# The first bf16 part of queries and keys: cast by GpSimd instead of ScalarE

## The edit

The third step of `save_qk` is gone. In its place the first step of `split_step`, which GpSimd runs (VectorE for the first instance), copies `qk` to the first bf16 part and then waits for that copy before its subtract. The wait for the store of the part buffer's last use moves along. A split now counts four steps on its semaphore and a save two, so the counts change; the third step leaves every list of ScalarE, where nothing else moves.

```diff
@@ split_step @@
             if step == 0:
-                wait(eng, qk_out, 3 * i + 3)
-                wait(eng, split, 3 * i)
+                wait(eng, qk_out, 2 * i + 2)
+                wait(eng, parts_out[r], 16 * turn3(kind, k, off))
+                alone(eng, eng_passed)
+                eng.tensor_copy(part(r, 0), both(qk)).then_inc(split, 1)
+                wait(eng, split, 4 * i + 1)
                 eng.tensor_tensor(both(rest), both(qk), part(r, 0), ALU.subtract).then_inc(split, 1)
             elif step == 1:
-                eng.wait_ge(split, 3 * i + 1)
-                wait(eng, parts_out[r], 16 * turn3(kind, k, off))
+                eng.wait_ge(split, 4 * i + 2)
                 alone(eng, eng_passed)
                 eng.tensor_copy(part(r, 1), both(rest)).then_inc(split, 1)
             else:
-                eng.wait_ge(split, 3 * i + 2)
+                eng.wait_ge(split, 4 * i + 3)
                 eng.tensor_tensor(part(r, 2), both(rest), part(r, 1), ALU.subtract).then_inc(split, 1)
...
@@ store_parts @@
-                wait(sp, split, 3 * i + 3)
+                wait(sp, split, 4 * i + 4)
...
@@ save_qk @@
                 if step == 0:
                     act.wait_ge(qk_ps, i + 1)
-                    wait(act, split, 3 * i - 2)
+                    wait(act, split, 4 * i - 2)
...
-                else:
-                    act.wait_ge(qk_out, 3 * i + 2)
-                    wait(act, parts_out[r], 16 * turn3(kind, k, off))
-                    op = act.activation(part(r, 0), both(qk), ACT.Copy)
                 op.then_inc(qk_out, 1)
...
@@ WORK of ScalarE, as in slot "A" @@
-                      (6, save_qk, "A", 5, 0), (6, save_qk, "A", 5, 1), (7, save_qk, "A", 5, 2), (8, save_v, "B1", 1),
+                      (6, save_qk, "A", 5, 0), (6, save_qk, "A", 5, 1), (8, save_v, "B1", 1),
```

More of the change, by code:

```diff
@@ L604, in _ @@
             start((invert_std, "x", 0), (invert_std, "x", 1))
-            pool.wait_ge(split, 3)
+            pool.wait_ge(split, 4)
             for i in (1, 2):
@@ L670, in read @@
                 i = place(kind, k, off)
-                return {"shift0": (shift_out, 2 * i + 1), "shift1": (shift_out, 2 * i + 2), "project": (qk_out, 3 * i + 2),
+                return {"shift0": (shift_out, 2 * i + 1), "shift1": (shift_out, 2 * i + 2), "project": (qk_out, 2 * i + 2),
                         "turn0": (ctx_done, 4 * i + 2), "turn1": (ctx_done, 4 * i + 4), "route": (route_v, NR * b + 1),
@@ L990, in _ @@
             WORK = {
-                "project A": [(0, save_norm_x, 0), (0, save_qk, "A", 0, 0), (0, save_qk, "A", 0, 1),
-                              (0, save_qk, "A", 0, 2), (0, save_v, "A", 0), (0, save_norm_x, 1),
-                              (0, save_qk, "A", 1, 0), (0, save_qk, "A", 1, 1), (0, save_qk, "A", 1, 2),
+                "project A": [(0, save_norm_x, 0), (0, save_qk, "A", 0, 0), (0, save_qk, "A", 0, 1), (0, save_v, "A", 0), (0, save_norm_x, 1),
+                              (0, save_qk, "A", 1, 0), (0, save_qk, "A", 1, 1),
@@ L994, in _ @@
                               (0, save_v, "A", 1), (0, save_norm_x, 2)],
-                "maxima A0": [(8, save_shift, "A", 0, 0), (8, send_shift, "A", 0, 0), (9, save_qk, "A", 2, 0), (9, save_qk, "A", 2, 1),
-                              (9, save_qk, "A", 2, 2), (11, save_v, "A", 2)],
+                "maxima A0": [(8, save_shift, "A", 0, 0), (8, send_shift, "A", 0, 0), (9, save_qk, "A", 2, 0), (9, save_qk, "A", 2, 1), (11, save_v, "A", 2)],
                 "attend A0": [(2, save_shift, "A", 0, 1), (3, send_shift, "A", 0, 1), (8, save_norm_x, 3), (10, save_heads, "A", 0, 0),
-                              (11, save_shift, "A", 1, 0), (12, send_shift, "A", 1, 0), (14, save_qk, "A", 3, 0), (14, save_qk, "A", 3, 1),
-                              (14, save_qk, "A", 3, 2)],
+                              (11, save_shift, "A", 1, 0), (12, send_shift, "A", 1, 0), (14, save_qk, "A", 3, 0), (14, save_qk, "A", 3, 1)],
@@ L1000, in _ @@
                 "attend A1": [(2, save_shift, "A", 1, 1), (3, send_shift, "A", 1, 1), (2, save_heads, "A", 0, 1), (9, save_v, "A", 3),
                               (11, save_shift, "A", 2, 0), (12, send_shift, "A", 2, 0), (10, save_heads, "A", 1, 0)],
-                "attend A2": [(0, scale_inner, 0), (1, save_norm1, 0), (2, save_heads, "A", 1, 1), (2, save_qk, "B0", 0, 0), (2, save_qk, "B0", 0, 1),
-                              (3, save_qk, "B0", 0, 2), (3, save_shift, "A", 2, 1), (4, send_shift, "A", 2, 1), (9, save_v, "B0", 0), (11, save_shift, "A", 3, 0), (12, send_shift, "A", 3, 0),
-                              (10, save_heads, "A", 2, 0), (13, save_qk, "B1", 0, 0), (13, save_qk, "B1", 0, 1), (13, save_qk, "B1", 0, 2)],
+                "attend A2": [(0, scale_inner, 0), (1, save_norm1, 0), (2, save_heads, "A", 1, 1), (2, save_qk, "B0", 0, 0), (2, save_qk, "B0", 0, 1), (3, save_shift, "A", 2, 1), (4, send_shift, "A", 2, 1), (9, save_v, "B0", 0), (11, save_shift, "A", 3, 0), (12, send_shift, "A", 3, 0),
+                              (10, save_heads, "A", 2, 0), (13, save_qk, "B1", 0, 0), (13, save_qk, "B1", 0, 1)],
@@ L1005, in _ @@
                 "attend A3": [(1, scale_inner, 1), (2, save_shift, "A", 3, 1), (3, send_shift, "A", 3, 1), (4, save_v, "B1", 0),
-                              (4, save_norm_x, 4), (2, save_heads, "A", 2, 1), (6, save_norm1, 1), (8, save_qk, "A", 4, 0), (8, save_qk, "A", 4, 1),
-                              (9, save_qk, "A", 4, 2), (12, route_exp, 0), (12, save_shift, "B0", 0, 0), (13, send_shift, "B0", 0, 0),
+                              (4, save_norm_x, 4), (2, save_heads, "A", 2, 1), (6, save_norm1, 1), (8, save_qk, "A", 4, 0), (8, save_qk, "A", 4, 1), (12, route_exp, 0), (12, save_shift, "B0", 0, 0), (13, send_shift, "B0", 0, 0),
@@ L1008, in _ @@
                               (10, save_heads, "A", 3, 0)],
                 "first B0": [(2, save_shift, "B0", 0, 1), (2, save_heads, "A", 3, 1), (3, send_shift, "B0", 0, 1),
-                            (5, save_qk, "B1", 1, 0), (5, save_qk, "B1", 1, 1), (6, save_qk, "B1", 1, 2),
+                            (5, save_qk, "B1", 1, 0), (5, save_qk, "B1", 1, 1),
                             (8, save_v, "B0", 1), (8, scale_inner, 2), (10, save_heads, "B0", 0, 0), (10, save_shift, "B1", 0, 0),
@@ L1013, in _ @@
                 "first B1": [(2, save_shift, "B1", 0, 1), (2, save_heads, "B0", 0, 1), (3, send_shift, "B1", 0, 1), (4, save_v, "B1", 1),
-                            (6, save_norm1, 2), (9, save_qk, "B0", 2, 0), (9, save_qk, "B0", 2, 1), (10, save_heads, "B1", 0, 0),
-                            (10, save_qk, "B0", 2, 2), (10, save_norm2, -1), (11, save_shift, "B0", 1, 0), (12, send_shift, "B0", 1, 0),
+                            (6, save_norm1, 2), (9, save_qk, "B0", 2, 0), (9, save_qk, "B0", 2, 1), (10, save_heads, "B1", 0, 0), (10, save_norm2, -1), (11, save_shift, "B0", 1, 0), (12, send_shift, "B0", 1, 0),
                             (14, save_context, "B0", 0)],
                 "next B0": [(1, save_shift, "B0", 1, 1), (2, save_heads, "B1", 0, 1), (2, send_shift, "B0", 1, 1),
-                            (6, save_qk, "B1", 2, 0), (6, save_qk, "B1", 2, 1), (7, save_qk, "B1", 2, 2),
+                            (6, save_qk, "B1", 2, 0), (6, save_qk, "B1", 2, 1),
                             (8, save_v, "B0", 2), (10, save_context, "B1", 0), (10, save_heads, "B0", 1, 0), (10, save_shift, "B1", 1, 0),
@@ L1022, in _ @@
                             (5, save_norm2, 0), (6, save_norm1, 3), (9, save_qk, "B0", 3, 0), (9, save_qk, "B0", 3, 1),
-                            (10, save_heads, "B1", 1, 0), (10, save_qk, "B0", 3, 2),
+                            (10, save_heads, "B1", 1, 0),
                             (11, save_shift, "B0", 2, 0), (12, send_shift, "B0", 2, 0), (12, save_context, "B0", 1)],
                 "second B0": [(1, save_shift, "B0", 2, 1), (2, save_heads, "B1", 1, 1), (2, send_shift, "B0", 2, 1),
-                            (6, save_qk, "B1", 3, 0), (6, save_qk, "B1", 3, 1), (7, save_qk, "B1", 3, 2),
+                            (6, save_qk, "B1", 3, 0), (6, save_qk, "B1", 3, 1),
                             (8, save_v, "B0", 3), (10, save_context, "B1", 1), (10, save_heads, "B0", 2, 0), (10, save_shift, "B1", 2, 0),
@@ L1030, in _ @@
                             (5, save_norm2, 1), (6, save_norm1, 4), (9, save_qk, "B0", 4, 0), (9, save_qk, "B0", 4, 1),
-                            (10, save_heads, "B1", 2, 0), (10, save_qk, "B0", 4, 2),
+                            (10, save_heads, "B1", 2, 0),
                             (11, save_shift, "B0", 3, 0), (12, send_shift, "B0", 3, 0), (12, save_context, "B0", 2)],
@@ L1036, in _ @@
                             (12, save_context, "B0", 3), (10, save_heads, "B1", 3, 0)],
-                "B0": [(2, save_shift, "B0", 0, 1), (2, save_heads, "A", 3, 1), (3, send_shift, "B0", 0, 1), (5, save_qk, "B0", 1, 0), (5, save_qk, "B0", 1, 1),
```

(8 more changed lines are left out.)

## The computation

```python
# x: (16, 256, 128) f32; 16 heads of 8
def attn(x):                                  # kind "A", once for each of 16 sequences
    q, k, v = (x @ Wq.T), (x @ Wk.T), (x @ Wv.T)         # each reshaped to (B, S, H, 8)
    energy = einsum('bqhd,bkhd->bhqk', q, k)
    return einsum('bhqk,bkhd->bqhd', softmax(energy / sqrt(128)), v)

def block(x):
    n1 = ln(x) * g1 + b1
    mha_probs = softmax(mean(n1, axis=1) @ rw + rb)
    for m in (0, 1):                          # kinds "B0" and "B1", two attentions per sequence
        q, k, v = n1 @ wq[m] + bq[m], n1 @ wk[m] + bk[m], n1 @ wv[m] + bv[m]
        out[m] = softmax(q @ k.T / sqrt(8)) @ v @ wo[m] + bo[m]
    x = x + sum_m(out[m] * mha_probs[m])
    n2 = ln(x) * g2 + b2
    # top 2 of 8 experts by softmax(mean(n2) @ ffn_rw + ffn_rb)
    return x + sum(p_e * (gelu(n2 @ fw1[e]) @ fw2[e]) for the 2 experts)

x = x + layernorm(attn(layernorm(x)))
x = x + layernorm(block(layernorm(x)))
```

## Where the time went without the edit

| what | value |
| --- | --- |
| median of three runs | 837.04 us |
| the profiled execution's own time | 837.52 us |
| its span in the profile | 835.7 us |
| TensorE matmuls busy | 782.8 us (94%) |
| VectorE busy | 701.0 us (84%) |
| ScalarE busy | 626.7 us (75%) |
| GpSimd busy | 265.3 us (32%) |
| chain that ended last | PE 72%, issue 6%, ACT 4%, DVE 4%, POOL 2% |

### Profiler output for the unedited kernel

How to read it: one execution, slowest core, us unless ns; L and a number is a source line. 1 busy time by engine, 2 the same in 40 slices (tenths; PEclk the granted TensorE clock), 3 DMA queues, 4 the chain that set the end, 5 groups by cost and what they waited for, 6 DMA issues and landing times.

```text
span 835.7 us, 24912 instructions
## 1 busy us (share of the span) xinstructions
PE 782.8 (94%) x7652; PEld 524.7 (63%) x7652; DVE 701.0 (84%) x1855; ACT 626.7 (75%) x1388; POOL 265.3 (32%) x420
## 2 busy tenths in 40 slices
PE   4788899999999999999999999999999999998995
PEld 2455566666666666666666666666666566655884
DVE  4878899999899998989998999898896977882776
ACT  5477788787887887878788887878786777777651
POOL 5224433242433333414243332422331321100334
PEclk9999999999999999999999999999999999999999
DMA  6542423223222322223222222235522332200011
GB/s 185 102 78 57 90 82 87 78 80 88 83 80 73 89 76 80 86 70 95 70 82 83 76 89 76 77 91 134 129 73 63 80 81 74 79 3 3 26 32 44
DMA packets 59014, 65.25 MB, mean 78 GB/s; under 512 B 6475, under 2 KB 53196, under 8 KB 54540
## 3 DMA queue, kind: packets, MB, share of 16 engines
q1 hardware_dynamic: 57228, 63.74, 29.2%
q10 hardware_dynamic: 1728, 0.79, 0.4%
HBM read 42.69 MB, written 20.97 MB: 76 GB/s over the span
## 4 chain that ended last, share of the span: by engine, by line
PE 72%; issue 6%; ACT 4%; DVE 4%; POOL 2%; DVEq 1%; ACTq 1%; DMA 0%; POOLq 0%
PE o_ps L792 20%; PE e_ps L774 20%; PE s_ps L764 15%; PE miscY L710 4%; PE miscX L685 3%; PE miscY L716 2%; PE miscX L750 2%; ACT probs L893 2%; DVE rowmax L1136 1%; ACT heads_out L899 1%; PE miscX L741 1%; PE miscY L697 1%; POOL result L646 1%; POOL rsf L640 1%; ACTq L912 1%
## 5 line engine op out<-in xcount | busy, mean ns | idle before, releaser
L1136 DVE TENSOR_REDUCE rowmax<-s_ps 128x2 f32<-128x512 f32 x768 | 502.5, 680 | 76.1 <-PE s_ps L764 74.6
L893 ACT ACTIVATE probs<-e_ps 128x512 f32<-128x512 f32 x768 | 443.1, 595 | 130.7 <-PE e_ps L774 118.4
L774 PE MATMUL e_ps<-qs,ks 128*128 128x256 bf16 x1536 | 295.7, 274 | 14.3 <-ACT probs L893 9.3
L764 PE MATMUL s_ps<-ks,qs 126*128 126x256 bf16 x1536 | 295.9, 274 | 5.9 <-DVE rowmax L1136 4.3
L792 PE MATMUL o_ps<-probs,vext 128*32 128x256 f32 x3072 | 205.6, 385 | 0.7 <-ACT probs L893 0.7
L774 PEld LDWEIGHTS e_ps<-qs,ks 128*128 128x128 bf16 x1536 | 114.8, 98 | 133.3 <-ACT probs L893 67.7
L764 PEld LDWEIGHTS s_ps<-ks,qs 126*128 126x128 bf16 x1536 | 148.0, 98 | 32.8 <-DVE rowmax L1136 9.7
L792 PEld LDWEIGHTS o_ps<-probs,vext 128*32 128x32 f32 x3072 | 80.1, 109 | 74.3 <-issue 27.9
L377 POOL TENSOR_TENSOR rest<-qk,parts 128x512 f32<-128x512 f32 x47 | 54.5, 1160 | 202.3 <-ACT parts L933 202.3
L385 POOL TENSOR_TENSOR parts<-rest,parts 128x512 bf16<-128x512 f32 x47 | 54.6, 1162 | 3.8
L899 ACT ACTIVATE heads_out<-o_ps 128x256 f32<-128x256 f32 x96 | 35.4, 369 | 5.8 <-PE o_ps L792 5.7
(11 more groups left out here) (136 smaller groups left out, 838.2 us busy)
## 6 DMA issues: line engine op xcount, KB each, us to landing
part_scratch<-parts SPq DMA_DIRECT2D x48, 384.0 KB, 2.8
qs<-part_scratch SPq DMA_DIRECT2D x46, 192.0 KB
ks<-part_scratch SPq DMA_DIRECT2D x46, 192.0 KB
qs<-part_scratch SPq DMA_DIRECT2D x46, 128.0 KB
ks<-part_scratch SPq DMA_DIRECT2D x46, 128.0 KB
qs<-part_scratch SPq DMA_DIRECT2D x50, 64.0 KB
ks<-part_scratch SPq DMA_DIRECT2D x50, 64.0 KB
w<-fw SPq DMA_DIRECT2D x16, 128.0 KB, 3.0
```

Of the source, the lines that this page charges most:

```text
L764: last = pe.matmul(s_ps[(r + h) % 3][:, q * T:(q + 1) * T], qs[r][0:SHIFT, h, q * 128:(q + 1) * 128], ks[r][0:SHIFT, h, :], start=True, st ...
L774: last = pe.matmul(e_ps[h % 2][:, q * T:(q + 1) * T], ks[r][:, h, q * 128:(q + 1) * 128], qs[r][:, h, :], start=True, stop=True)
L893: act.activation(probs[:, h, :], e_ps[h % 2][:, :], ACT.Exp).then_inc(e_done, 1)
L1136: dve.tensor_reduce(rowmax[:, h // HALF, :, h % HALF:h % HALF + 1], s_ps[(ring3(kind, k, off) + h) % 3][:, :].rearrange("p (q n) -> p q n" ...
```

## Timing with the edit

Slower: a run takes 1.2% more time than it did.

The kernel after took 847.44 us (median of four runs, 847.01 to 847.85) against 837.33 us for the kernel before in the same comparison. The ratio is 1.0121, with a 95% interval of 1.0109 to 1.0134: some 10 us slower. The span of the profiled execution is 845.4 us (835.7 us before).

What follows compares the result with a forecast made beforehand. The prediction took TensorE to set the pace, busy 19.78 of 20 us in the steady stage. It summed 837.0 - 3.4 (ScalarE relief) - 0.2 (start) + 1.0 (VectorE held up) = 834.4 us, range 829.5 to 838.5.

Steps and rivals of the forecast that it cites:

- ScalarE made it at once after the second save, so the split ends at about the same moment: In the split of queries and keys: moving the cast to GpSimd makes its stores and loads not later by anything that matters.
- 0.1 us on average: In VectorE's products: estimated delay per instance from GpSimd's added 0.61 us cast sometimes catching one; 1 us taken off the gain.
- VectorE has about 2 us of 20 to absorb it: In the steady stage: VectorE, busy 18.04 of 20 us, has about 2 us of room for GpSimd's delays.
- The slower branch: VectorE's products stretched by most of 0.61 us, a sixth reaching TensorE, 0.1 us for each of 47: 841.7 us; chance 0.10.
- Relief of ScalarE, 3.4 us: At TensorE waits on exponentials behind a cast: one 0.21 us wait in three instances goes, 3.4 us over 48 instances.

## Review

### Why the prediction was wrong

The prediction was 834.4 us, a small gain; measured were 847.44 us.

**The main cause.** The loop has three attention instances per turn, and GpSimd splits the queries and keys of each in one block: with the change cast, subtract, cast, subtract. Two VectorE instructions per turn, the scaling of `u` from `ys` (a layer norm) and the subtract of the maximum on `lg` (the routing logits), called products here, fell onto GpSimd instructions of such a block and were held until these ended: 1.99 us for 0.60 us, and 1.13 us for 0.22 us. With three `s_ps` buffers VectorE's row maxima then came too late for TensorE, whose loads for the plain scores waited 26.8 us in all for 9.7. A turn grew from 44.54 to 45.81 us; over the nine turns in which `u` was held this is 11.4 us, and the rest of the program made 1.7 of them good in the profiled runs. With the group of `u` alone moved one head, the kernel took 840.38 us; with the product on `lg` moved as well, 833.22 us, with all the casts still on GpSimd. The same moves in the kernel before gave 836.22 us, which is nearly nothing.

**"ScalarE made it at once after the second save, so the split ends at about the same moment": wrong, and the step from which the rest follows.** In the slots where it matters ScalarE's list had the two saves of the projections at one head and the cast at the next, with an exponential between. GpSimd stood idle for that time, and `u` ran in that gap. After the change GpSimd began its cast at 303.46, 0.05 us after `u` had begun, and went straight on to a subtract of 1.16 us. From the end of the second save to the end of the split it took 4.61 us before (299.89 to 304.50) and 4.07 us after (303.27 to 307.34), 0.54 us less, and it is 0.54 us less in the block that meets `lg` too. The block's first instruction began 0.19 us behind that save where it had begun 1.41 us behind. It changed sides for the product on `lg` too: before, this began 0.06 us ahead of a GpSimd subtract and went through in 0.22 us; after, 0.07 us behind it. The block moved against VectorE's order, which I never laid side by side.

**"0.1 us on average" of delay to VectorE per instance, "and VectorE has about 2 us of 20 to absorb it": mis-sized.** I spread the meetings as if they were chance. In a loop with fixed order they are not: in each of nine turns the two halves of `u` took the same 1.99 us, and the product on `lg` the same 1.13 us. The extra hold was 1.39 us and 0.91 us per turn of three instances, against 0.3 us by my average. Part of this was made good: the shift products lost less than before (26.0 us for 33.6), though the low parts of the shift lost more (19.3 us for 15.9). And the room was not enough where it was needed: with `u` held for only 0.37 us (GpSimd's cast added, ScalarE's left in place) a turn stayed at 44.53 us; with 1.39 us it did not.

**The slower branch named the right mechanism and too small a size.** It had GpSimd's added casts stretch VectorE's products, but it bounded each stretch by the cast's 0.61 us and let a sixth of it reach TensorE. Of the 2.30 us of holds per turn 1.27 us came through, more than half. But a product waits for whatever GpSimd instruction it meets, also for one that was there before the change: the second half of `u` was held by the subtract, not by the new cast, and so was `lg`. The run that added GpSimd's cast and left ScalarE's in place had the same GpSimd load and took 837.67 us, no loss. What counted was when the block began and whether it had gaps, not how long it was in sum.

**Relief of ScalarE, 3.4 us: the right wait, and the size in part by luck.** The forecast was one wait of 0.21 us less per turn, at TensorE's loads of the shifted scores behind the cast. With both products out of the way, the ratio to the kernel before is 0.9947 with the cast on GpSimd and 0.9989 with it on ScalarE. The difference, 0.42% or 3.5 us, is what the moved cast is worth there, give or take some 1.6 us by the two intervals. The named wait (in the kernel before at 301.76 and, a turn later, at 346.30) is gone there. But a turn is only 0.27 us shorter (44.42 for 44.69), 2.4 us over nine turns; the rest lies outside the loop, where nothing was worked out. With ScalarE's cast cut to 2 columns and nothing else changed the wait is gone too, a turn is 0.12 us shorter (44.42 for 44.54), and the gain was 1.0 us (ratio 0.9988); the 0.2 us that such a small cast still takes are in it. All waits of these loads behind exponentials together did not fall: 69.9 us with the cast on GpSimd and both products moved, 70.2 us with it on ScalarE and the same moves.

The Trainium skill, in "SBUF — State Buffer", section "Who interferes with whom", says that VectorE and GpSimd share one pair of ports, that `tensor_scalar` in a two-port mode, or an instruction with two SBUF inputs against a GpSimd instruction that reads SBUF, contends for it, and that one side "fully blocks" for the whole instruction of the other. This trace agrees on the hold: the held products end within 0.1 us of the end of a GpSimd instruction (305.39 against 305.31, and 338.60 against 338.58), and the product of `context`, which has one input in PSUM, kept its 0.28 us where it began inside a GpSimd cast (at 337.19, in the cast from 336.71 to 337.32). The Trainium skill gives the ports there to whichever side issues first; going by the starts in the profile this does not come out, as `u` began 0.05 us ahead of the cast and was held all the same. The runs show the meeting and its cost; that the port is the reason is the Trainium skill's statement, and no run here took it apart.

What stays open: the kernel with the block one exponential later (850.13 us) was slower still than the kernel after. Its loss per turn is much the same (45.87 us for 45.81), so most of the extra 2.7 us lies outside the nine turns and is not explained. That its loss per turn comes from a shift product and the product on `lg`, which stood one behind the other and took about 1.1 us each, is read from its trace only; no run moved these.

### What to carry to other kernels

Before work is handed to GpSimd, lay its new timeline beside VectorE's, instruction by instruction, for one turn of the loop: what counts is which VectorE scalar product (TENSOR_SCALAR) then starts inside or just ahead of a GpSimd instruction, and a shift of 0.13 us, as at `lg`, decided over a hold of 0.91 us. Work that GpSimd can start earlier is not safer: the old wait for another engine may have been the gap that VectorE used. Where a product is caught, a move of it by one or two heads is cheap, and here it turned a loss of 1.2% into a gain of 0.5%.

### What was unexpected of the hardware

A VectorE product that begins, by the profile, 0.05 us ahead of a GpSimd instruction is held by it all the same: the scaling of `u` at 303.41 against the cast at 303.46 (0.75 us for 0.35), and its second half at 304.07 against the subtract at 304.15 (1.32 us for 0.34). In the kernel before, a product on `lg` of only 2 columns that began 0.06 us ahead (333.73 against 333.79) went through in 0.22 us. So the start in the profile does not tell by itself which of the two is held.

The VectorE instruction for the low part of the shift, with two tensor inputs in SBUF, is held in the same way: it took up to 1.12 us in the kernel after, where one that began at 580.93 ended at 582.05, 0.03 us behind a GpSimd subtract (157 ns at least; 177 ns at most in the kernel before).
